# Eight products of a cleared tile at the start of TensorE's program

## The chip, the cores and the metric

The kernel runs on one core of a Trainium2 chip. The time is device microseconds of one execution on that core; several runs are taken and their median is quoted. Beside it stands one profiled execution, whose trace gives every instruction's start and duration. Its span runs from the first instruction to the last.

## What is computed

Two layers stand behind one another, on x of 8 sequences by 128 tokens by 512 features, float32. Each layer first passes x through a linear map with a low-rank adapter that is chosen for each sequence, and then through a routed mixture of rank-16 experts; the second mixture has a base weight as well. The result is added to x.

```python
x = x + _L0_ffn_ref(_L0_cond_ref(x, weight, bias, lora_A, lora_B, itok_B_0_4), route_w, A, Bw)
x = x + _L1_ffn_ref(_L1_cond_ref(x, itok_B_0_15, W, lora_A, lora_B), W_base, b_base, W_router, A_stack, B_stack)
```

## The kernel before

The kernel first folds weights together and then runs through the tokens. In the folding stage, TensorE multiplies the second layer's linear map W (its columns are called w1) by the stacked expert, router and base weights, in four chunks of 128 input features (k = 0 to 3). It does the same for the first layer (w0). After that it goes through four pairs of sequences: scores, adapter, routing, experts, each pair's first layer beside the layer-two work of the pair before it.

Float32 precision of most products is got by splitting each operand into a high and a low part of a faster type (fp32r) and adding three products (`products`, L353 to 359, whose matmul is L358). ScalarE writes the high part (`high_first`, L680, recorded at L635) and VectorE subtracts it from the exact value to get the low part (`low_w1`, L777, recorded at L767). Chunk k = 0 of w1 is the exception: `multiply_first_w1(0)` multiplies it as plain float32, eight matmuls at L412, four of 256 columns and then four of 392, so that TensorE can start as soon as the chunk has landed and needs no split. Chunks 1 to 3 (L414 and following) wait for VectorE's low parts through the semaphore `cat1_w1_low`.

Each engine runs its own written-out list in order and waits on semaphores:

- SyncE issues the DMA of w1's chunk 0 first (L227, recorded at L215), then the labels, chunks 1 to 3, the four chunks of w0 (L232), the rest of w1 (L233) and x (L212).
- GpSimd begins with constants, among them `ident` (L273 to 276), a tile of 128 by 128 float32.
- TensorE's list (from L531): chunks 0 to 3 of w1, then four chunks of w0 (`multiply_w0`, L391), then block (2, 0) of w1 (L536), which waits for `cat1_w1_low` to reach W1_LOW_ALL (L535), then the first scores (L439) and `multiply_bias0` (L399). TensorE's first instruction waits for chunk 0 alone (`cat1_w1_in[0]`).
- VectorE's list (from L879): low parts of chunks 1, 2, 3, then half of the packing of w0 (L875), the low part of chunk 0, sums, and at L891 the low part of the rest of w1, which completes W1_LOW_ALL.

TensorE's products go to PSUM banks; `BANK_OF[F_G0]` is bank 0, named `bank_x1_u1`. Its first writer in the kernel before is `multiply_bias0`, which starts with `start=True`.

Of the kernel before, what the change touches and what calls it, by code (L numbers as in the profile page):

```python
# [12 lines left out]
P = 128  # L13
# [5 lines left out]
def adaln_ffn_kernel(nc, x_turned, labels, w0_cat0, lora_a0, exp_b, cat1_w1, lora1, b_base, out):  # L19
# [9 lines left out]

    B, S, D = out.shape  # L30
    L0, _, _, R0 = lora_a0.shape
    L1, _, _, _, R1 = lora1.shape
    RE = R1
    KC = D // P
# [26 lines left out]
    with ExitStack() as ctx:  # L61
        def sb(name, shape, dt=F32):
            return ctx.enter_context(nc.sbuf_tensor(name, shape, dt))

        def sem(name):
            return ctx.enter_context(nc.semaphore(name))

        ident = sb("ident", [P, P])
        diag = sb("diag", [P, NCAT + KC - 1])  # L70
        expert_no = sb("expert_no", [P, E])

# [53 lines left out]
        banks = [bank_x1_u1[:, :], bank_l0[0], bank_l0[1], bank_gated1[:, :],  # L126
                 acc[0][:, 0:512], acc[0][:, 512:1024], acc[1][:, 0:512], acc[1][:, 512:1024]]
# [16 lines left out]
        def base_part(t):  # L144
# [2 lines left out]
            return acc_of(t)[:, at:at + 2 * w].rearrange("p (a b) -> p a b", a=2)[:, :, 0:HB]  # L147

        labels_in, exp_b_in, b_base_in, lora1_gathered, w1_rest_in = (  # L150
            sem(n) for n in ("labels_in", "exp_b_in", "b_base_in", "lora1_gathered", "w1_rest_in"))
        x_loaded = [sem(f"x_loaded_{i}") for i in range(2)]
# [27 lines left out]
        F_M0, F_M0_LAST, F_G0 = 4, 5, 7  # L180
        F_G1 = 9
        BANK_OF = (5, 7, 4, 6, 1, 3, 4, 0, 5, 4, 5, 6, 7)
# [2 lines left out]
        W1_LOW_ALL = 2 * KC  # L185

        FIRST = 2

        Z_G0, Z_U0, Z_U1, Z_G1_STACK = 1, 2, 3, 4

# [16 lines left out]
        def _(sp):  # L207
# [9 lines left out]
            def named(row, a, b, most):  # L217
                _, values = nc.values_load_multi_w_load_instructions(
                    labels_n[0:1, row, a:b], engines=(mybir.EngineType.SP,), min_val=0, max_val=most)
                return values  # L220
# [127 lines left out]
        def _(pe):  # L348
# [20 lines left out]
            def multiply_w1(c, n, chunks=range(KC)):  # L369

                a, b = BLOCKS[n]
                bank = fill(F_M1[c][n]) if chunks[0] == 0 else banks[BANK_OF[F_M1[c][n]]]
                at = NCAT + c * P
                for k in chunks:
                    last = products(bank[:, 0:b - a], [t[:, k, at:at + P] for t in cat1_w1_s],
                                    [t[:, k, a:b] for t in cat1_w1_s], k == 0, k == KC - 1)
                if chunks[-1] == KC - 1:
                    last.then_inc(prep_filled, 1)
# [24 lines left out]
            def multiply_first_w1(k):  # L403

                if k == 0:

                    pe.wait_ge(cat1_w1_in[0], 16)
                    for n, (a, b) in reversed(tuple(enumerate(BLOCKS))):
                        for c in range(FIRST):  # L410
                            at = NCAT + c * P
                            pe.matmul(banks[BANK_OF[F_M1[c][n]]][:, 0:b - a], cat1_w1_n[:, 0, at:at + P],  # L412
                                      cat1_w1_n[:, 0, a:b], start=True, stop=False, skip_group_check=True)
                    return  # L414
                for piece, n in enumerate((1, 0)):
                    pe.wait_ge(cat1_w1_low, 2 * (k - 1) + piece + 1)
                    for c in range(FIRST):
                        multiply_w1(c, n, range(k, k + 1))
# [109 lines left out]
                         ).then_inc(y_filled, 1)  # L528

            for k in range(KC):  # L531
                multiply_first_w1(k)
            for k in range(KC):
# [228 lines left out]
        def _(dve):  # L762
# [14 lines left out]
            def low_w1(n, chunks, a, b):  # L777
                dve.wait_ge(cat1_w1_high, n + 1)
                low(cat1_w1_s[LOW][:, chunks, a:b], cat1_w1_n[:, chunks, a:b], cat1_w1_s[HIGH][:, chunks, a:b]
                    ).then_inc(cat1_w1_low, 1)  # L780
# [92 lines left out]
            def pack_w0(k):  # L873
# [2 lines left out]
                                w0_cat0_n[:, k, 0:D].rearrange("p (d c) -> p c d", c=KC)[:, KC // 2:KC, :]  # L876
                                ).then_inc(w0_high_packed, 1)

            for k in range(1, KC):  # L879
                low_w1(2 * k - 1, k, NB, NFIRST)  # L880
                low_w1(2 * k, k, 0, NB)
# [124 lines left out]
```

## Time and profile before

| | |
|---|---|
| median of 3 runs | 95.81 us (95.46 to 95.97) |
| the profiled execution | 96.31 us |
| its span in the trace | 94.3 us |
| TensorE matmul busy | 85.3 us, 90% of the span |
| first matmul starts | 4.33 us after the span's start |

The profiled execution is 0.50 us above the median and 2.0 us above its own span; the 2.0 us lie before the first and after the last instruction of the trace.
### The profile page before, as it was taken

How to read it: one execution, taken by the hardware profiler on the slowest of the kernel's cores; microseconds unless marked ns; L12 is line 12 of the kernel's file. 1: busy time of each engine (PE TensorE's matmuls, PEld its weight loads, DVE VectorE, ACT ScalarE, POOL GpSimd, SP SyncE). 2: the span in 40 equal slices, each digit the busy share in tenths (PEclk: the TensorE clock that was granted, in tenths of full speed). 3: DMA queues.
4: the chain of work that ended last, by engine and by line, in shares of the span. 5: the costliest groups of instructions: out<-in, count | busy, mean ns of one | idle time of the engine just before them, and what ended most of it. 6: DMA issues, size and time to landing. Idle time of an engine off the chain costs nothing.

```text
span 94.3 us, 1676 instructions
## 1 busy us (share of the span) xinstructions
PE 85.3 (90%) x572; PEld 80.8 (86%) x572; DVE 55.0 (58%) x194; ACT 32.8 (35%) x93; POOL 23.1 (24%) x47
## 2 busy tenths in 40 slices
PE   0199999999999999998999999999999999997950
PEld 0175999999999999996899999999999999997830
DVE  0041999142284953148669558669648689642880
ACT  5163978437215721322224140405230414222010
POOL 7993001999550013504000200400200200000000
PEclk9999999999999999999999999999999999999995
DMA  3999999823610089900005603020002020000036
GB/s 32 354 341 356 395 399 345 244 89 88 150 40 0 0 256 230 158 7 7 0 0 116 217 0 112 6 111 0 0 0 111 7 94 17 0 0 3 0 122 211
DMA packets 7018, 10.90 MB, mean 116 GB/s; under 512 B 738, under 2 KB 4322, under 8 KB 7010
## 3 DMA queue, kind: packets, MB, share of 16 engines
q1 hardware_dynamic: 7010, 10.80, 36.7%
q8 instruction: 4, 0.07, 0.3%
q14 instruction: 4, 0.03, 0.1%
HBM read 7.70 MB, written 2.10 MB: 104 GB/s over the span
## 4 chain that ended last, share of the span: by engine, by line
PE 81%; DVE 9%; DMA 4%; issue 1%; ACT 1%; DVEq 0%
PE acc L358 46%; PE layer L439 10%; PE acc L412 5%; PE layer L358 4%; DMA cat_w_n<-in_cat_w_dram 4%; PE bank_x_u L358 3%; PE layer L391 3%; PE layer L350 2%; PE bank_x_u L350 2%; PE layer L449 1%; PE acc L503 1%; DVE gated L846 1%; PE bank_x_u L399 1%; PE bank_gated L350 1%; PE bank_gated L391 1%
## 5 line engine op out<-in xcount | busy, mean ns | idle before, releaser
L358 PE MATMUL acc<-m_b,x_t 128*128 128x408 f32 x84 | 17.9, 356 | 0.0
L358 PEld LDWEIGHTS acc<-m_b,x_t 128*128 128x128 f32 x84 | 15.1, 188 | 0.0
L358 PE MATMUL acc<-cat_w_s 128*128 128x256 f32 (+1 forms) x84 | 14.6, 330 | 0.0
L358 PEld LDWEIGHTS acc<-cat_w_s 128*128 128x128 f32 x84 | 13.3, 201 | 0.6 <-issue 0.6
L358 PE MATMUL acc<-m_a,x_t 128*128 128x256 f32 x84 | 12.3, 285 | 0.0
L358 PEld LDWEIGHTS acc<-m_a,x_t 128*128 128x128 f32 x84 | 11.2, 191 | 0.1
L767 DVE TENSOR_TENSOR cat_w_s<-cat_w_n,cat_w_s 128x512 fp32r<-128x512 f32 (+3 forms) x8 | 5.8, 761 | 8.2 <-ACT cat_w_s L635 8.0
L439 PE MATMUL layer<-m,x_t 128*128 128x168 f32 x64 | 10.3, 306 | 0.0
L305 POOL CAST m_b<-lora_g 128x64 fp32r<-128x64 f32 x8 | 1.9, 236 | 30.9 <-PE acc L358 30.9
L439 PEld LDWEIGHTS layer<-m,x_t 128*128 128x128 f32 x64 | 9.4, 189 | 0.0
L412 PE MATMUL acc<-cat_w_n 128*128 128x256 f32 (+1 forms) x8 | 4.7, 768 | 4.3 <-DMA cat_w_n<-in_cat_w_dram 4.3
L635 ACT ACTIVATE x_t<-x_f 128x512 fp32r<-128x512 f32 x8 | 5.1, 632 | 8.4 <-DVE x_f L815 8.2
L412 PEld LDWEIGHTS acc<-cat_w_n 128*128 128x128 f32 x8 | 2.5, 330 | 5.3 <-DMA cat_w_n<-in_cat_w_dram 4.3
L792 DVE TENSOR_TENSOR m_f<-acc,diag 128x256 f32<-128x256 f32 (+1 forms) x8 | 3.9, 497 | 5.5 <-PE acc L358 4.5
L635 ACT ACTIVATE cat_w_s<-cat_w_n 128x512 fp32r<-128x512 f32 (+3 forms) x8 | 5.2, 682 | 5.3 <-DMA cat_w_n<-in_cat_w_dram 5.1
L311 POOL TENSOR_TENSOR m_a<-m_f,m_a 128x256 fp32r<-128x256 f32 x4 | 3.6, 912 | 12.1 <-ACT m_a L635 12.1
L870 DVE TENSOR_TENSOR y<-acc,b_base_all 128x512 f32<-128x512 f32 x7 | 4.8, 689 | 3.0 <-PE acc L358 2.7
L358 PE MATMUL acc<-exp_b_s,gated_t 128*128 128x256 f32 x42 | 6.3, 287 | 0.0
L311 POOL TENSOR_TENSOR m_b<-m_f,m_b 128x392 fp32r<-128x392 f32 x4 | 4.3, 1078 | 6.9 <-ACT m_b L635 6.9
L767 DVE TENSOR_TENSOR x_t<-x_f,x_t 128x512 fp32r<-128x512 f32 x8 | 5.5, 693 | 0.1
L358 PEld LDWEIGHTS acc<-exp_b_s,gated_t 128*128 128x128 f32 x42 | 5.5, 189 | 0.0
L635 ACT ACTIVATE u<-acc 128x32 fp32r<-128x32 f32 x7 | 1.4, 201 | 10.3 <-PE acc L358 10.3
(101 smaller groups left out, 144.4 us busy)
## 6 DMA issues: line engine op xcount, KB each, us to landing
x_t<-in_x_turned_dram SPq DMA_DIRECT2D x4, 512.0 KB, 4.0
cat_w_n<-in_cat_w_dram SPq DMA_DIRECT2D x4, 452.0 KB, 5.2
out_dram<-y SPq DMA_DIRECT2D x7, 256.0 KB, 2.0
w_cat_n<-in_w_cat_dram SPq DMA_DIRECT2D x4, 340.5 KB, 8.2
g_stack<-g SPq DMA_DIRECT2D x3, 196.0 KB, 4.6
cat_w_n<-in_cat_w_dram SPq DMA_DIRECT2D x1, 512.0 KB, 9.5
lora_a_g<-in_lora_a_dram SPq DMA_DIRECT2D x8, 64.0 KB, 2.1
exp_b_n<-in_exp_b_dram SPq DMA_DIRECT2D x1, 512.0 KB, 8.5
```

The lines of the kernel that those rows point to most:

```text
L305: pool.tensor_copy(m1_b[HIGH][:, :, at:at + R1], src).then_inc(a1_high, 1)
L311: return pool.tensor_tensor(dst, exact, high.bitcast(F32), ALU.subtract)
L350: return pe.matmul(dst, src, ident[:, :], start=start, stop=True, is_transpose=True, skip_group_check=True)
L358: last = pe.matmul(dst, left[a], right[b], start=start and n == 0, stop=stop and n == 2, skip_group_check=True)
L391: last = pe.matmul(bank[:, at:at + SIDE], w0_packed[:, k, c, :], side0, start=k == 0 and at == 0, stop=k == KC - 1, skip_group_check=True)
L399: last = pe.matmul(bank[0:U0, 0:SIDE], w0_cat0_n[:, j, D + SIDE:D + SIDE + U0], w0_cat0_n[:, j, D:D + SIDE], start=j == 0, stop=j == KC - ...
L412: pe.matmul(banks[BANK_OF[F_M1[c][n]]][:, 0:b - a], cat1_w1_n[:, 0, at:at + P], cat1_w1_n[:, 0, a:b], start=True, stop=False, skip_group_c ...
L439: last = pe.matmul(bank_l0[side][:, 0:N0], x_t[q % 2][:, c, side, :], m0[side][:, c, :], start=c == 0, stop=c == KC - 1, skip_group_check= ...
L635: return act.activation(dst, src, ACT.Copy, **more)
L767: return dve.tensor_tensor(dst, exact, high.bitcast(F32), ALU.subtract)
L792: dve.tensor_tensor(m1_f[:, c % 2, a:b], banks[BANK_OF[F_M1[c][n]]][:, 0:b - a], diag[:, at + a:at + b], ALU.add).then_inc(prep_low, 1)
L870: dve.tensor_tensor(y[:, side, :].rearrange("p (a b) -> p a b", a=2), base_part(t), b_base_all[:, :].rearrange("p (a b) -> p a b", a=2), A ...
```

## The change

A tile `nought` of 128 by 128 float32 and a semaphore are added. VectorE clears the tile as its first instruction. TensorE waits for that as its first instruction, then multiplies the tile by itself eight times, each time into the first 128 columns of bank 0, and goes on as before. Nobody reads these products.

```diff
         ident = sb("ident", [P, P])
+        nought = sb("nought", [P, P])
...
+        nought_ready = sem("nought_ready")
...
+        WARM = 8
...
+            pe.wait_ge(nought_ready, 1)
+            for _ in range(WARM):
+                pe.matmul(banks[BANK_OF[F_G0]][:, 0:P], nought[:, :], nought[:, :], start=True, stop=True,
+                          skip_group_check=True)
             for k in range(KC):
                 multiply_first_w1(k)
...
+            dve.memset(nought[:, :], 0.0).then_inc(nought_ready, 1)
             for k in range(1, KC):
                 low_w1(2 * k - 1, k, NB, NFIRST)
```

## Rows read from the trace of the kernel before

**Rows 1.** Page, busy time by engine, and slices with TensorE's busy tenths.
```profile
PE 85.3 (90%) x572; PEld 80.8 (86%) x572; DVE 55.0 (58%) x194; ACT 32.8 (35%) x93; POOL 23.1 (24%) x47
...
PE   0199999999999999998999999999999999997950
```

**Rows 2.** TensorE's waits: line, releaser, us in total, times, longest.
```profile
PE acc L412 <- DMA cat_w_n<-in_cat_w_dram: 4.3, 1, 4.3
PE bank_x_u L350 <- DVE u L767: 0.7, 2, 0.5
PE bank_gated L350 <- DVE gated L846: 0.4, 1, 0.4
PE layer L358 <- ACT gated_t L635: 0.4, 1, 0.4
```

**Rows 3.** Chain that ended last, in order of time: start, us, what.
```profile
0.75 3.54 DMA cat_w_n<-in_cat_w_dram
...
4.33 4.69 PE acc L412 x8
9.02 5.91 PE acc L358 x36
14.94 0.69 PE layer L391 x6
...
18.64 2.14 PE acc L358 x12
...
24.48 1.42 PE acc L358 x12
...
26.36 2.13 PE acc L358 x12
```

**Rows 4.** Timeline, 0 to 1.2 us: start, us, engine, line, instruction.
```profile
0.74 1.28 ACT L635 ACT_TABLE_LOAD   x1 [0.74 <-PEq L996]
0.74 0.20 POOL L273 MEMSET ident<- 128x128 f32 x1 [0.29 <-POOLq L996]
0.75 0.39 SPq L215 DMA_DIRECT2D cat_w_n<-in_cat_w_dram  x1
```

**Rows 5.** Groups by line, VectorE, 0 to 6.5 us: busy us, mean ns, idle before.
```profile
L767 DVE TENSOR_TENSOR cat_w_s<-cat_w_n,cat_w_s 128x512 fp32r<-128x512 f32 x1 | 0.7, 692 | 6.1 <-ACT cat_w_s L635 6.1
```

**Rows 6.** The tile bank_x_u up to 35 us: durations min/median/max, first and last start.
```profile
L399 PE MATMUL bank_x_u<-w_cat_n x8: 278/279/304, 23.0 to 23.8; 128*33 128x136 f32 x8
```

**Rows 7.** Groups by line and shape, 4.3 to 8.2 us: TensorE's loads and matmuls.
```profile
L412 PEld LDWEIGHTS acc<-cat_w_n 128*128 128x128 f32 x8 | 2.5, 330 | 5.3 <-DMA cat_w_n<-in_cat_w_dram 4.3 <-issue 0.6
...
L412 PE MATMUL acc<-cat_w_n 128*128 128x392 f32 x4 | 2.8, 861 | 0.0
L412 PE MATMUL acc<-cat_w_n 128*128 128x256 f32 x4 | 2.1, 674 | 4.3 <-DMA cat_w_n<-in_cat_w_dram 4.3
```

**Rows 8.** The same groups, loads alone, 8.8 to 9.9 and then 10.3 to 14.6 us.
```profile
L358 PEld LDWEIGHTS acc<-cat_w_s 128*128 128x128 f32 x6 | 1.4, 330 | 0.3 <-issue 0.3
...
L358 PEld LDWEIGHTS acc<-cat_w_s 128*128 128x128 f32 x29 | 4.5, 189 | 0.0
```

**Rows 9.** Stretches: us, busy us of each engine (instructions), granted clock, DMA share, GB/s.
```profile
0.00:4.30 4.30, 0.00 (x0) 0.00 (x0) 0.00 (x0) 1.28 (x1) 3.67 (x14) 1.00 0.58 177
4.30:8.20 3.90, 3.87 (x8) 2.56 (x9) 1.17 (x2) 2.01 (x3) 3.50 (x1) 1.00 0.98 338
8.20:10.10 1.90, 1.90 (x8) 1.58 (x7) 0.89 (x2) 1.49 (x3) 0.00 (x0) 1.00 1.01 393
10.10:14.90 4.80, 4.80 (x33) 4.80 (x33) 4.75 (x11) 3.51 (x7) 0.00 (x0) 1.00 1.06 395
...
92.00:94.30 2.30, 0.00 (x0) 0.00 (x0) 0.00 (x0) 0.00 (x0) 0.00 (x0) 0.52 0.60 208
```

**Rows 10.** Timelines of VectorE and TensorE: low parts and chunk 2's first matmuls.
```profile
9.21 0.69 DVE L767 TENSOR_TENSOR cat_w_s<-cat_w_n,cat_w_s 128x512 fp32r<-128x512 f32 x1 [1.99 <-ACT cat_w_s L635]
...
11.20 0.52 PE L358 MATMUL acc<-cat_w_s 128*128 128x256 f32 x3
...
15.68 1.23 DVE L767 TENSOR_TENSOR cat_w_s<-cat_w_n,cat_w_s 128x1024 fp32r<-128x1024 f32 x1
```

**Rows 11.** ScalarE's timeline from 8 us: the high part of chunk 2.
```profile
8.55 1.75 ACT L635 ACTIVATE cat_w_s<-cat_w_n 128x512 fp32r<-128x512 f32 x3 [2.11 <-DMA cat_w_n<-in_cat_w_dram]
```

## The prediction

> **What bounds the kernel now.** I read the page's busy shares first: TensorE's matmuls cover 90% of the span, and its slices read 9 nearly throughout, from the second on [rows 1]. Its waits come next. One is long, the 4.3 us for the first weights; the others sum to 1.5 us and lie late in the program [rows 2]. The chain that ended last says the same: a DMA from 0.75 us, then TensorE from 4.33 us on without a piece of another engine through the whole folding stage [rows 3]. So the end moves in two ways only: TensorE's first real matmul moves off 4.33 us, or what stands behind it is done faster.
>
> The first can't move forward. It is set by a DMA that was issued at 0.75 us [rows 4] and landed 3.5 us later [rows 3]; the change touches neither the issue nor the queue.
>
> The second has something in it. The eight plain matmuls of chunk 0 take 674 ns (256 columns) and 861 ns (392) on average, and their weight loads 330 ns [rows 7]. From 8.8 to 9.9 us loads of the same shape still take 330 ns; from 10.3 us on they take 189 ns [rows 8]. The granted-clock column reads 1.00 over all of this, but also over the 4.3 us in which no matmul ran [rows 9], so here I go by the durations: TensorE worked at the lower level, 1.2 GHz, from 4.33 us to a rise shortly after 10 us, and at 2.4 GHz from then on. Before the rise it had worked without a pause for some 5.8 us [rows 7 to 9]. The only lower reading of the column is at the end, 0.52 after 92 us, where TensorE does nothing [rows 9]. An earlier rise is what the change could buy, and the question is whether eight matmuls ahead of the wait buy it.
>
> **The change part by part.** Nothing is removed or moved. Added are one clearing, one wait and eight matmuls with their loads.
>
> *The clearing on VectorE.* GpSimd clears a tile of the same size, `ident`, in 0.20 us from 0.74 us [rows 4]; I take 0.2 us for VectorE, with 0.1 and 0.6 us as bounds (half of it; and the same with a late start). Its first work before is at 6.06 us, after 6.1 us of waiting for ScalarE [rows 5]. Those 6.1 us hide it: cost 0. Queued behind it on VectorE are the low parts, which need nothing earlier than 6 us.
>
> *The wait on TensorE.* It holds back the eight added matmuls, and behind them chunk 0. It ends at about 0.74 + 0.2 + 0.05 = 1.0 us (an estimate from the `ident` row, with a few hundredths for the semaphore). Chunk 0 can't start before 4.33 us, so 3.3 us are free.
>
> *Eight matmuls of 128 columns.* The trace has no plain float32 matmul of 128 columns at the lower clock. The chain gives 4.69 us for the eight of chunk 0, four of 256 and four of 392 columns, so 2592 columns [rows 3]; that is 1.81 ns a column, with the first load and the way through the array in it. By columns the eight added ones (1024) take 1.9 us. Bounds: no cheaper than 8 x 189 / 330 of that, 1.1 us, if the clock were high at once; no dearer than load and matmul of 256 columns one after the other, 8 x (0.330 + 0.674) = 8.0 us [rows 7]. I take 1.9 us, since successive matmuls overlap in every row of this engine: the eight of chunk 0 sum to 4.9 us of records [rows 7] in 4.69 us of time [rows 3], and their loads add nothing. So TensorE is done at about 1.0 + 1.9 = 2.9 us, 1.4 us before the weights land: cost 0. If this cover were gone, all 1.9 us would lie on the path.
>
> *The bank.* The eight write bank 0, whose first user before starts at 23.0 us [rows 6]: no new wait.
>
> *The clock.* After the eight, TensorE stands idle from 2.9 to 4.33 us, and then does just what it did before. What the trace shows is that after an idle stretch 2.4 GHz came only when some 5.8 us had been worked without a pause. The change puts 1.9 us of work, a pause of 1.4 us, and then the same work. By this row I take it that the pause parts the two and the rise stays where it is: gain 0. The bounds of this term are wide and are priced under the rivals: from 0 to -1.3 us.
>
> *Sum.* Against the profiled execution: 96.31 + 0 + 0 + 0 = 96.31 us. That is 0.50 above the median of the runs, by a spread that the change does not touch, so the forecast for the median is 95.8 us.
>
> **How far an earlier rise could carry.** Work at 1.2 GHz takes twice as long, so each us by which the rise comes earlier saves half a us of TensorE's time, until something else is late. Next late is VectorE. The first low part of chunk 2 is ready at 9.21 + 0.69 = 9.90 us, and TensorE takes up chunk 2 at 11.20 us [rows 10]: 1.3 us of slack, and no more, because that low part follows ScalarE's high part, which waited for a DMA until 8.55 us [rows 11]. So the cap is 1.3 us, reached when the rise comes 2.6 us earlier, at about 7.5 us. At full clock a chunk takes 6 x 1.42/12 + 6 x 2.13/12 = 1.78 us, by the later groups of twelve [rows 3]. Chunks 2 and 3 and w0 would follow 1.3 us early. The next fixed point is the low part of the rest of w1, ready at 15.68 + 1.23 = 16.91 us [rows 10] for work that starts at 18.64 us [rows 3]: slack 1.7 us, more than 1.3. After that TensorE's chain is its own and shifts as a whole.
>
> **The rivals.**
>
> *The rise comes earlier (faster).* For it: the first work is known to matter, since the clock was low after an idle start; nothing in the trace of before shows how the chip treats work with a pause of 1.4 us in it. Against it: no rise before 10 us although TensorE had been at it since 4.33 us, so 1.9 us ahead of a pause are little. Its time: from 95.81 - 1.3 = 94.5 us (rise at 7.5 us or before) to about 95.3 us (rise 1 us earlier), middle 94.9 us.
> The Trainium skill (TensorE: Matmul & The Clock Gate, section Why this matters for your kernels) advises to put matmuls ahead when one wants to measure at the full clock, which speaks for this rival; its section Loop structure matters more than you think says that a long wait for a DMA between matmuls lets the array go cold, which speaks against the change. The same page (Part 1) puts the whole penalty of a cold start below 1% of a typical span, and calls it variable from run to run; here that would be at most 0.94 us, and the rival would give 94.9 us at best. The trace shows more: 5.8 us at half speed are 2.9 us, 3% of the span, of which the data allow 1.3 to be won back.
>
> *The eight outlast the wait (slower).* Place: TensorE's list between 1.0 and 4.33 us. It decides at 3.3 / 8 = 0.41 us a matmul: dearer than that, and chunk 0 is late. At the upper bound, 1.0 us each, chunk 0 starts at 9.0 instead of 4.33 us. By then TensorE would have worked 8.0 us in a row and stand at 2.4 GHz, so chunk 0 takes 2.3 us and chunk 1 1.8 us, to 13.1 instead of 11.2 us: 1.9 us late, 97.7 us. Against it: matmuls overlap in all rows, and 1.81 ns a column gives 0.23 us each.
>
> *The change does not do what it says.* Products of zeros may count for nothing with the clock, or the eight may start late. Either gives 95.8 us, as in the forecast, by another way.
>
> *Spread.* The point at which the clock rises need not be the same in all executions; half a us of rise to either side is a quarter of a us of time, and the runs of before lie 0.5 us apart. It shifts the median by some 0.2 to 0.5 us either way without the change.
>
> **How the numbers follow.** No effect, for whatever reason: 0.77, 95.8 us, of itself between 95.3 and 96.3. The earlier rise: 0.18, 94.5 to 95.3 us. The eight outlast the wait: 0.05, 96 to 97.7 us. About 0.5% (0.48 us) is what a measurement of this kernel can tell from no change. Of the first case I give 0.08 to each side beyond that by spread. Faster: 0.08 + 0.17 = 0.25; slower: 0.08 + 0.04 = 0.12; the same: 0.63. The range must hold eight in ten and take in the middle of the faster rival: 94.9 to 96.4 us.
>
> **What would show it right or wrong.** In the profile of the changed kernel: eight new matmuls between about 1.0 and 3 us (the term of 1.9 us); chunk 0 still starting at 4.3 us (cover); the loads of chunk 0 still at 330 ns and those after some 10 us at 189 ns (no earlier rise); chunk 2 still starting near 11.2 us. Wrong: loads of 189 ns in chunk 0 or early in chunk 1, TensorE waiting for VectorE at chunk 2 near 9.9 us, and an end about 1.3 us earlier; or chunk 0 starting after 4.4 us. A rise that comes at another time by itself could imitate either, so one profile of after does not settle it.

## The result, and the profile after

The changed kernel is faster: 94.15 us against 95.92 us, medians of six runs each, a ratio of 0.983 with a 95% interval of 0.980 to 0.985. That is 1.77 us, 1.4 to 1.9 by the interval. Medians here and below are of all runs, while ratios leave out runs that lie over 1.5% above the fastest of their kernel. The prediction said 95.8 us, with a range from 94.9 to 96.4 us; the measured time lies below it. Line numbers of the kernel after are larger by 4 on TensorE (L412 is L416, L358 is L362, L391 is L395) and by 8 on VectorE and ScalarE (L767 is L775, L635 is L643).

The page of the changed kernel, first its span, then busy time by engine and two slice rows; it answers [rows 1].

```profile
span 92.2 us, 1709 instructions
...
PE 86.2 (94%) x588; PEld 82.1 (89%) x588; DVE 55.5 (60%) x195; ACT 32.7 (35%) x93; POOL 23.1 (25%) x47
...
PE   5997999999999999989999999999999999998950
```

TensorE's count went from 572 to 588: sixteen more records of matmuls, not eight. The first slice reads 5 where it read 0, and the fourth (6.9 to 9.2 us) reads 7 where it read 9: a short wait that was not there before.

The timeline of the first us, on VectorE, TensorE's loads and TensorE; it answers [rows 4, 5].

```profile
0.84 0.17 DVE L887 MEMSET nought<- 128x128 f32 x1 [0.84 <-PEq L1005]
...
1.06 3.30 PEld L537 LDWEIGHTS bank_x_u<-nought 128*128 128x128 f32 x16 [1.06 <-DVE nought L887]
1.06 3.49 PE L537 MATMUL bank_x_u<-nought 128*128 128x128 f32 x16 [1.06 <-DVE nought L887]
...
4.28 1.82 PEld L416 LDWEIGHTS acc<-cat_w_n 128*128 128x128 f32 x8
4.39 2.02 PE L416 MATMUL acc<-cat_w_n 128*128 128x256 f32 x7
```

The sixteen take 3.49 us, to 4.55 us. Chunk 0 follows at 4.39 us (matmul records overlap) without any idle time. The wait is filled to the end, not to 2.9 us as forecast. In this execution chunk 0 had landed at 4.09 us, so the sixteen even ran 0.3 us past the landing.

Groups by line and shape up to 12 us: the loads of the sixteen, of chunk 0 and of chunks 1 to 3, and the matmuls of chunk 0; they answer [rows 7, 8].

```profile
L362 PEld LDWEIGHTS acc<-cat_w_s 128*128 128x128 f32 x33 | 4.7, 188 | 1.3 <-DVE cat_w_s L775 1.3
L537 PEld LDWEIGHTS bank_x_u<-nought 128*128 128x128 f32 x16 | 3.3, 316 | 1.1 <-DVE nought L887 1.1
L416 PEld LDWEIGHTS acc<-cat_w_n 128*128 128x128 f32 x8 | 1.4, 190 | 0.4
...
L416 PE MATMUL acc<-cat_w_n 128*128 128x392 f32 x4 | 1.5, 492 | 0.0
L416 PE MATMUL acc<-cat_w_n 128*128 128x256 f32 x4 | 1.0, 380 | 0.0
```

Chunk 0's loads take 190 ns where they took 330, and its matmuls 380 and 492 ns where they took 674 and 861 [rows 7]. TensorE is at 2.4 GHz when it takes up the first weights. Start to start, the added matmuls are 0.213 us apart up to the one at 4.00 us and 0.11 to 0.12 us apart from 4.16 us on: the clock rose there, after 3.0 us of unbroken work. The loads of chunks 1 and 2 now wait for VectorE, 1.3 us in all: TensorE has caught up with the data.

The chain that ended last (start, us, what), which answers [rows 3].

```profile
1.96 5.74 DMA cat_w_n<-in_cat_w_dram
7.72 0.64 ACT cat_w_s L643
8.38 0.70 DVE cat_w_s L775
9.13 3.84 PE acc L362 x24
12.97 0.69 PE layer L395 x6
...
16.68 2.14 PE acc L362 x12
```

The chain no longer runs through chunk 0. It begins with the DMA of chunk 2, goes through its high and low parts, and reaches TensorE at 9.13 us; chunk 2 was taken up at 11.20 us before [rows 10]. w0 starts at 12.97 instead of 14.94 us, block (2, 0) at 16.68 instead of 18.64 us [rows 3]: 2.0 us, and the span ends 2.1 us earlier. The gain is made before 13 us and nothing gives it back.

A second profile of the changed kernel, 94.00 us, begins its chain otherwise:

```profile
1.06 3.49 PE bank_x_u L537 x16
4.55 2.34 PE acc L416 x8
6.92 5.76 PE acc L362 x36
12.68 0.69 PE layer L395 x6
```

Here TensorE alone leads to w0, at 12.68 us, although the loads of chunks 1 and 2 wait for VectorE here too, 0.66 and 0.21 us. So TensorE and the data are about level by then, and which of them the chain names differs from one execution to the next. The clock rose at 4.1 us in both profiles.

### The profile page after: what moved, and what is told of

It reads as the page before. It is cut to its first block, busy times and chain, and to the rows that moved or that the text cites. A ratio compares the mean times of both kernels' runs of the same rounds, so it can differ in the third digit from the quotient of the medians.

```text
span 92.2 us, 1709 instructions
## 1 busy us (share of the span) xinstructions
PE 86.2 (94%) x588; PEld 82.1 (89%) x588; DVE 55.5 (60%) x195; ACT 32.7 (35%) x93; POOL 23.1 (25%) x47
## 4 chain that ended last, share of the span: by engine, by line
PE 76%; DVE 10%; DMA 6%; issue 1%; ACT 1%; SPq 1%; DVEq 0%
PE acc L362 45%; PE layer L443 10%; DMA cat_w_n<-in_cat_w_dram 6%; PE layer L362 4%; PE bank_x_u L362 3%; PE layer L395 3%; PE layer L354 2%; PE bank_x_u L354 2%; PE layer L453 2%; PE acc L507 1%; DVE gated L854 1%; PE bank_x_u L403 1%; PE bank_gated L354 1%; PE bank_gated L395 1%; PE acc L513 1%
## 5 line engine op out<-in xcount | busy, mean ns | idle before, releaser
L362 PE MATMUL acc<-m_b,x_t 128*128 128x408 f32 x84 | 17.9, 356 | 0.0
L362 PEld LDWEIGHTS acc<-m_b,x_t 128*128 128x128 f32 x84 | 15.1, 188 | 0.0
L362 PE MATMUL acc<-cat_w_s 128*128 128x256 f32 (+1 forms) x84 | 13.8, 315 | 0.5 <-DVE cat_w_s L775 0.5
L362 PEld LDWEIGHTS acc<-cat_w_s 128*128 128x128 f32 x84 | 12.4, 188 | 1.3 <-DVE cat_w_s L775 1.3
L362 PE MATMUL acc<-m_a,x_t 128*128 128x256 f32 x84 | 12.3, 285 | 0.0
L362 PEld LDWEIGHTS acc<-m_a,x_t 128*128 128x128 f32 x84 | 11.2, 191 | 0.1
L309 POOL CAST m_b<-lora_g 128x64 fp32r<-128x64 f32 x8 | 2.6, 329 | 30.9 <-PE acc L362 30.9
L443 PE MATMUL layer<-m,x_t 128*128 128x168 f32 x64 | 10.3, 306 | 0.0
L775 DVE TENSOR_TENSOR cat_w_s<-cat_w_n,cat_w_s 128x512 fp32r<-128x512 f32 (+3 forms) x8 | 5.8, 760 | 6.6 <-ACT cat_w_s L643 6.6
L643 ACT ACTIVATE x_t<-x_f 128x512 fp32r<-128x512 f32 x8 | 5.1, 632 | 8.4 <-DVE x_f L823 8.2
L643 ACT ACTIVATE cat_w_s<-cat_w_n 128x512 fp32r<-128x512 f32 (+3 forms) x8 | 5.2, 682 | 4.5 <-DMA cat_w_n<-in_cat_w_dram 4.3
L362 PE MATMUL acc<-exp_b_s,gated_t 128*128 128x256 f32 x42 | 6.3, 287 | 0.0
L775 DVE TENSOR_TENSOR x_t<-x_f,x_t 128x512 fp32r<-128x512 f32 x8 | 5.5, 692 | 0.1
L362 PEld LDWEIGHTS acc<-exp_b_s,gated_t 128*128 128x128 f32 x42 | 5.5, 189 | 0.0
L643 ACT ACTIVATE u<-acc 128x32 fp32r<-128x32 f32 x7 | 1.4, 201 | 10.3 <-PE acc L362 10.3
L537 PE MATMUL bank_x_u<-nought 128*128 128x128 f32 x16 | 3.5, 407 | 1.1 <-DVE nought L887 1.1
L293 POOL MEMSET g_stack<- 128x5184 f32 x1 | 4.4, 4423 | 0.0
```

The costliest lines, as they stand in the source:

```text
L293: pool.memset(g1_stack[:, :, :].bitcast(F32), 0.0).then_inc(zeroed, 1)
L309: pool.tensor_copy(m1_b[HIGH][:, :, at:at + R1], src).then_inc(a1_high, 1)
L362: last = pe.matmul(dst, left[a], right[b], start=start and n == 0, stop=stop and n == 2, skip_group_check=True)
L443: last = pe.matmul(bank_l0[side][:, 0:N0], x_t[q % 2][:, c, side, :], m0[side][:, c, :], start=c == 0, stop=c == KC - 1, skip_group_check= ...
L537: pe.matmul(banks[BANK_OF[F_G0]][:, 0:P], nought[:, :], nought[:, :], start=True, stop=True, skip_group_check=True)
L643: return act.activation(dst, src, ACT.Copy, **more)
```

## The experiments

Two questions were open: does the clock explain the gain, and what of the work ahead of the weights brings the rise forward? Ratios below are to the kernel before, run beside each kernel; "records" are matmuls as the trace lists them, two for one call on plain float32. Records, idle time and the rise of the clock are those of one profiled execution each; the rise is where loads go from 330 to 189 ns and where the trace's clock records begin.

| kernel | records, from to (us) | idle before chunk 0 (us) | clock rises (us) | median (us) | ratio, 95% interval |
|---|---|---|---|---|---|
| tile only | none | 4.4 | 8.6 | 95.71 | 0.998 (0.994 to 1.002) |
| four early | 8, 1.06 to 3.14 | 1.15 | 9.2 | 95.77 | 0.996 (0.992 to 1.000) |
| four mid | 8, 1.84 to 3.92 | 0.35 | 7.4 | 94.66 | 0.989 (0.985 to 0.993) |
| four late | 8, 2.32 to 4.40 | 0 | 8.6 | 94.85 | 0.989 (0.985 to 0.993) |
| six early | 12, 1.06 to 3.99 | 0.34 | 7.1 | 94.21 | 0.984 (0.980 to 0.988) |
| the change again (eight) | 16, 1.06 to 4.55 | 0 | 4.1 | 94.08 | 0.983 (0.979 to 0.986) |
| twelve | 24, 1.06 to 5.40 | 0 | 4.0 | 95.31 | 0.994 (0.990 to 0.998) |
| twenty | 40, 1.06 to 7.87 | 0 | 5.5 | 96.69 | 1.007 (1.002 to 1.012) |

From w0's start to the end of the span every one of these profiles takes 79.1 to 79.6 us, and the two of the kernel before 79.4 us. So what a kernel gains or loses is gained or lost before w0, to within 0.4 us.

**The kernel before, again**

> The kernel before, profiled a second time. Two things are read from it. First, where TensorE's clock rises: if the point is not tied to the program, it lies elsewhere than the 10.16 us of the first profile, and the end moves by half of the difference. Second, when the last part of w1's chunk 2 lands: 8.53 us in the profile of before, 7.70 us in that of the changed kernel. If the change itself (the tile, the start of TensorE's program) makes the landing earlier, it is near 8.5 us again; if landings vary by themselves, it lies anywhere between about 7.7 and 8.6 us.

One profile, 95.95 us. Its chain:

```profile
0.74 3.40 DMA cat_w_n<-in_cat_w_dram
4.19 4.69 PE acc L412 x8
8.88 5.56 PE acc L358 x36
14.44 0.69 PE layer L391 x6
```

Chunk 0 takes the same 4.69 us, but w0 starts at 14.44 instead of 14.94 us. The clock rose at about 9.2 us, after 5.0 us of work, where the first profile has some 5.8. And VectorE's first low part of chunk 2 comes 1.2 us earlier than the 9.21 us of [rows 10]:

```profile
8.05 1.84 DVE L767 TENSOR_TENSOR cat_w_s<-cat_w_n,cat_w_s 128x512 fp32r<-128x512 f32 x3 [0.55 <-ACT cat_w_s L635]
```

Chunk 2 had landed at 7.36 us, earlier even than the 7.70 us with the change. Both the rise and the landings vary from one execution to the next, without any change.

**The tile, without the multiplications**

```diff
             pe.wait_ge(nought_ready, 1)
-            for _ in range(WARM):
-                pe.matmul(...)
```

> The tile, its clearing and TensorE's wait, but none of the added multiplications. Theory (the clock rises earlier because TensorE starts working at 1.06 us instead of 4.33 us): no gain, 95.9 us, weight loads of chunk 0 still at about 330 ns. Rival (the new layout or the early clearing makes the DMAs land earlier): a gain of 0.4 us or more, with chunk 2 landing near 7.7 us instead of 8.5 us.

Median 95.71 us, ratio 0.998 with 1 in its interval. In its profile the loads of chunk 0 take 330 ns and chunk 2 lands at 8.01 us. So the layout and the clearing give nothing that can be told from zero, and by the interval at most 0.6 of the 1.77 us; the rest is the multiplications'.

**Four instead of eight, early and late**

```diff
-        WARM = 8
+        WARM = 4
```

> Four multiplications instead of eight, that is 8 records instead of 16, from 1.06 us to about 2.95 us, then a pause of 1.4 us until the weights land. Theory A (work counts only if no pause parts it from what follows): no gain, 95.9 us, rise as late as before. Theory B (the amount of work done ahead counts, pause or not): about half of the gain of 1.77 us, so some 95.0 us, with the rise some 1.8 us earlier than before. This is the case that the prediction had priced.

and for the late ones, beside that,

```diff
+            dve.memset(m1_f[:, :, 0:600], 0.0)
             dve.memset(nought[:, :], 0.0).then_inc(nought_ready, 1)
```

> Again four multiplications (8 records), but VectorE first clears 1200 columns of a tile that is used later, so that they run from about 2.4 us to 4.3 us and join the first weights without a pause. Theory A (unbroken work counts): the unbroken stretch starts 1.9 us earlier than in the kernel before, so the rise comes about 1.9 us earlier on average and the gain is about 0.95 us: 95.0 us. Theory B (the amount counts): the same as with the four early ones, also 95.0 us. The two runs with four are to be read together: A if they differ, B if they agree.

The timelines of TensorE, of the four early ones and then of the four late ones:

```profile
1.06 2.08 PE L537 MATMUL bank_x_u<-nought 128*128 128x128 f32 x8 [1.06 <-DVE nought L887]
4.29 4.03 PE L416 MATMUL acc<-cat_w_n 128*128 128x256 f32 x7 [1.15 <-DMA cat_w_n<-in_cat_w_dram]
```

```profile
2.32 2.08 PE L537 MATMUL bank_x_u<-nought 128*128 128x128 f32 x8 [2.32 <-DVE nought L888]
4.38 4.04 PE L416 MATMUL acc<-cat_w_n 128*128 128x256 f32 x7
```

The same 2.08 us of work, once with 1.15 us of idle time behind it and once with none. The early ones give 95.77 us, a ratio whose interval just reaches 1; the late ones give 94.85 us, 1.05 us below the kernel before, where theory A had set 0.95 us. Theory B, by which both give 95.0 us, falls. The runs of the early ones reach from 94.46 to 96.25 us, so a gain of some tenths is not excluded, but a full share is. The gain of the late ones stands on their median alone: their profiled execution is the slowest of the six (95.24 us), and in it the clock rose only at 8.6 us, after 6.2 us of unbroken work, no earlier than with the tile only.

**Six early, and four in the middle**

```diff
-        WARM = 8
+        WARM = 6
```

> Six multiplications (12 records, 1.06 us to about 4.0 us), so the pause before the weights is only some 0.5 us instead of 1.4 us with four or none with eight. Theory A (a pause resets what went before): no gain, 95.8 us. Theory B (a short pause costs only its share): most of the gain, 94.3 to 94.6 us.

```diff
-        WARM = 8
+        WARM = 4
...
+            dve.memset(m1_f[:, :, 0:370], 0.0)
             dve.memset(nought[:, :], 0.0).then_inc(nought_ready, 1)
```

> Four multiplications (8 records) once more, held back by a clearing of 740 columns, so that they run from about 1.85 us to 3.95 us: as much work as with the four early and the four late ones, with a pause of some 0.5 us ahead of the weights, as with the six early ones. If it is the length of the pause that decides, this comes near the four late ones (94.85 us), some 94.7 to 95.1 us. If the six early ones gained because they are 12 records and not 8, this gains no more than the four early ones, 95.5 to 95.8 us.

Six give 94.21 us, so theory A in its strict form falls too: a pause does not reset everything. The row of the four in the middle, and its loads:

```profile
1.84 2.08 PE L537 MATMUL bank_x_u<-nought 128*128 128x128 f32 x8 [1.84 <-DVE nought L888]
4.27 3.96 PE L416 MATMUL acc<-cat_w_n 128*128 128x256 f32 x8 [0.35 <-DMA cat_w_n<-in_cat_w_dram]
...
6.79 0.34 PEld L416 LDWEIGHTS acc<-cat_w_n 128*128 128x128 f32 x1 [0.32 <-issue]
7.41 0.19 PEld L416 LDWEIGHTS acc<-cat_w_n 128*128 128x128 f32 x1 [0.28 <-issue]
```

With as much work as the four early ones and 0.35 us of idle time instead of 1.15 us, it takes 94.66 us; the rise falls inside chunk 0, between its seventh load (0.34 us) and its eighth (0.19 us). So it was the pause, not the 8 records, that left the four early ones without their gain: with 0.35 us of idle time most of the gain was there, with 1.15 us none that can be told from zero. What lies between was not tried.

**Twelve and twenty: the slower rival**

```diff
-        WARM = 8
+        WARM = 12
```

> Twelve multiplications (24 records). They outlast the wait, which is the slower rival of the prediction, tried on purpose. If the clock rises at some 5.7 us (middle of the range), 21 records take 0.21 us and 3 take 0.11 us, so they end at about 6.1 us; chunk 0 then takes 2.2 us and chunk 1 1.8 us, so chunk 2 starts at about 10.1 us instead of 9.1 us: 0.9 us slower than the changed kernel, 95.1 us, still faster than before. If TensorE's time here were covered by the wait for chunk 2, it would be 94.2 us.

```diff
-        WARM = 8
+        WARM = 20
```

> Twenty multiplications (40 records), the slower rival at full size. If the clock rises at 4 to 6 us, 14 to 23 records take 0.21 us and the rest 0.11 us: the end lies at 6.9 to 7.9 us, chunk 0 (2.2 us) and chunk 1 (1.8 us) follow, and chunk 2 starts at 10.9 to 11.9 us, where the kernel before has 10.7 to 11.2 us. So 95.7 to 96.7 us: no gain left, or a loss. If work ahead costs nothing, 94.1 us.

Twelve give 95.31 us, 1.2 us behind the change (0.9 expected). Their profile shows 0.8 us of that against the second one of the change: w0 starts 0.44 us later (13.12 us), and near 40 us the chain waits on the DMA of `g_stack`, for 0.4 us more. Twenty give 96.69 us, by the ratio 0.7% slower than before. The chain of the twenty:

```profile
1.06 6.81 PE bank_x_u L537 x40
7.88 2.18 PE acc L416 x8
10.06 5.33 PE acc L362 x36
15.39 0.69 PE layer L395 x6
```

The added work itself stands at the head of the chain. Chunk 0 starts 3.5 us late and then takes 2.18 us instead of 4.69 [rows 3], so 1.0 us remains, which is what w0 (15.39 us) has lost against 14.44 us in the second profile of before. Against the second profile of the change chunk 0 starts 3.3 us later and w0 2.7 us: work ahead of the weights was free to the landing, and most of what ran past it came out at the end.

**The contents of the tile**

```diff
-            dve.memset(nought[:, :], 0.0).then_inc(nought_ready, 1)
+            dve.memset(nought[:, :], 0.7314).then_inc(nought_ready, 1)
```

> The changed kernel with the tile filled with 0.7314 instead of 0. If the contents don't matter to the clock, the same as the changed kernel: 94.1 us. If products of zeros count for less than others, the rise comes earlier than with zeros and the median is 0.1 to 0.3 us lower, since the end is then set by the landing of chunk 2.

94.42 us (94.00 to 94.76; ratio 0.986, 0.981 to 0.991): not faster than with zeros. In its profile the clock rose at 4.45 us, with zeros at 4.10 and 4.11 us. So the zeros lose nothing that these runs can tell.

**The change, with the high products first**

The products of chunks 1 to 3 in another order, the two high parts first:

```diff
-                    pe.wait_ge(cat1_w1_low, 2 * (k - 1) + piece + 1)
-                    for c in range(FIRST):
-                        multiply_w1(c, n, range(k, k + 1))
+                    pe.wait_ge(cat1_w1_high, done + 1)
+                    for i, (l, r) in enumerate(PASSES):
+                        if i == 1:
+                            pe.wait_ge(cat1_w1_low, done)
+                        for c in range(FIRST):
+                            ...
```

Here `done` is `2 * (k - 1) + piece + 1`.

> The changed kernel, and chunks 1 to 3 of w1 now do the product of the two high parts as soon as ScalarE has written them, and only then wait for VectorE's low parts; the same products in another order. Theory (with the clock up early, the start of chunk 2 waits for VectorE, 0.5 us in the profile of the changed kernel): a gain of 0.2 to 0.5 us over the changed kernel, 93.7 to 94.0 us. If the data are not the limit, 94.2 us as before.

94.10 us (93.26 to 94.51) beside 94.08 us for the change in the same set: no gain that can be told, where 0.2 to 0.5 us were expected. In its profile chunk 2 starts at 8.81 us, as in the second profile of the change (8.85 us): the first low part of chunk 1 was ready only at 7.10 us (6.56 us in the profile of the change), and what of chunk 1 stands behind it kept TensorE until 8.8 us. But the profile does not settle why nothing was gained. The clock rose 0.9 us later in it, at 5.0 us, and w0 still started 0.1 us earlier than in the second profile of the change; then 0.6 us went at 22.5 us, in a wait that neither profile of the change has:

```profile
22.51 0.33 PE L354 MATMUL layer<-ident,u 128*128 128x128 f32 x1 [0.36 <-ACT u L653]
```

ScalarE, which writes `u`, had been held up by the DMA of `lora_g`, which landed at 21.3 us. Whether the new order has a share in that, and what it would give without it, stays open.

## Why the prediction was wrong

*What bounds the kernel* was right: the first matmul on weights stayed at 4.3 to 4.4 us, and all of the gain came from work behind it being done faster.

*The clearing and the wait* were right: 0.17 us where 0.2 was set, TensorE started at 1.06 where 1.0 was set, and both lay under other waits.

*Eight matmuls of 128 columns* is the step that failed. The prediction counted calls in the code for the added work and records of the trace for its price. A call on plain float32 is two loads and two matmuls in the trace. The price of 1.81 ns a column came from eight records at L412, but these are only four calls (two blocks by FIRST = 2); `multiply_w0` shows the same, four calls for a chunk and eight records, the six of [rows 3] and the two below, as does `multiply_bias0` with four calls and eight records [rows 6]. So the added work was 16 records, 2048 columns, and by the same price 3.7 us; measured, 3.49 us. The bounds of 1.1 and 8.0 us held it, but the value taken, 1.9 us, was about half of it. The Trainium skill (FP8 and Floating Point Precision, section TensorE Precision Notes) says that true float32 takes four passes through the array; the trace agrees, since two records of 0.213 us at 1.2 GHz are 512 cycles for 128 columns.

```profile
15.47 0.40 PE L391 MATMUL bank_gated<-w_cat_n,w_packed 128*128 128x136 f32 x2
```

*The pause* was the consequence, and with it the term of the clock, put at 0: with 1.9 us of work, 1.4 us of idle time would have stood ahead of the weights; with 3.49 us there is none, the clock rose at 4.1 instead of some 10 us, and the kernel came out 1.77 us faster. What the prediction said of the case that it priced held: four calls, which are eight records with 1.15 us of idle time behind them, bring 95.77 us and no gain that can be told from zero. The Trainium skill (TensorE: Matmul & The Clock Gate, section Loop structure matters more than you think) says that a long DMA wait between matmuls lets the array go cold. No run here shows that: ahead of the 1.15 us of the four early ones the loads took 330 ns as they did behind it, so the clock had not risen yet, and the pause kept the rise late instead of undoing one.

*The rival "the rise comes earlier"* was the right mechanism, at 0.18. Its price was too low at the cap: 1.3 us from one profile in which chunk 2 landed at 8.53 us. In the second profile of before it landed at 7.36 us, its low part was ready at 8.74 us and TensorE took it up at 10.71 us, so the slack was 2.0 us. Measured were 1.77 us. A slack that rests on a DMA's landing in one execution has a spread of its own: 1.2 us between these two profiles.

*The rival "the eight outlast the wait"* was right in place: the added work costs nothing up to the landing and adds to the path after it. It decides at 0.41 us a call; measured is 0.43 at the lower clock, and the last few at 0.22, so that the eight end about when the weights land (4.09 and 4.40 us in the two profiles, chunk 0's first load at 4.28 and 4.44 us). The 1.4 us that the prediction had to spare were not there. Twelve lose most of the gain.

*Spread*: the clock rose at 10.16 and at about 9.2 us in two profiles of the kernel before, and at 8.6 us in that of the tile alone, so one us and a half, or 0.8 us of time; the 5.8 us of unbroken work were one execution's. Single runs of the kernel before lie between 94.8 and 96.6 us over all sets; the prediction had taken the 0.5 us between the first three for the spread.

## What to carry to other kernels

Count what one call becomes in the trace before pricing added calls: a line whose call count is known from the loops, against its xcount, gives the factor. When TensorE waits for the first weights at the lower clock, matmuls that nobody reads can bring the rise to 2.4 GHz forward, if they fill the wait (nearly) up to the landing and do not run far past it. Here 1.15 us of idle time behind them left no gain that can be told, and of the 3.3 us that twenty calls ran past the landing 2.7 us came out at w0. Look next at which data the faster engine will wait for, and take that slack from more than one execution.

## What the runs showed of the hardware that was not expected

- One call on plain float32 operands is recorded as two loads and two matmuls; of 128 columns, each takes 0.213 us from start to start at 1.2 GHz and 0.11 us at 2.4 GHz (the change and the twenty).
- The granted-clock column reads 1.00 over the first us of the kernel before [rows 9] and of the kernel after, while the loads take 330 ns; there the duration of the loads (330 or 189 ns) tells the level. The trace's own clock records begin only at the rise.
- The unbroken work ahead of the rise differed between executions: 2.9 us with the twelve, 3.0 us twice with the change, 4.4 us with the twenty, 4.2 to 5.8 us in the profiles with nothing ahead, 6.2 us with the four late ones.
- The clock rises with products of zeros as with others: at 4.10 and 4.11 us against 4.45 us with 0.7314 (94.15 and 94.08 us against 94.42 us).
- The landing of chunk 2 varied between executions, from 6.96 us (six early) to 8.53 us (before).
